# One gather of 1 KB rows for the first two edge sweeps of a graph network kernel, with the second half kept in edge order

### Which function is being tuned?

```python
def _L0_gnn_ref(h, w, src, dst, W1, b1, W2, b2, U1, c1, U2, c2):
    msg_in = jnp.concatenate([h[src], h[dst], w[:, None]], axis=1)
    msg = jax.nn.relu(msg_in @ W1 + b1) @ W2 + b2
    agg = jax.ops.segment_max(msg, dst, num_segments=n)
    ...
def _L1_gnn_ref(variables, factors, senders, receivers, Wm, bm, Wc, bc):
    x_i = variables[senders]
    x_j = factors[receivers]
    x = jnp.concatenate([x_i, x_j], axis=-1)
    msg = jax.nn.relu(x @ Wm + bm)
    agg = jax.ops.segment_sum(msg, senders, num_segments=variables.shape[0])
    ...
edge_index = jnp.stack([src, dst])
x = _layernorm(x + _L0_gnn_ref(x, edge_weight, src, dst, ...), axis=-1)
x = _layernorm(x + _L1_gnn_ref(x, L1_gnn_factors, src, dst, ...), axis=-1)
...
```

### Which lines change?

The two tables become the two halves of one table of 1 KB rows. Sweep one gathers whole rows, uses the first half, and stores the second half of each block in edge order to `factor_rows` in DRAM (256 KB a block, on SyncE's queue). Sweep two gathers nothing: SyncE's queue loads 256 KB of `factor_rows` a block, and neither GpSimd nor the index copies of ScalarE take part. Before GpSimd refills a slot in sweep one it waits for that slot's store too. The landing tiles are cut from the same SBUF area as before. Semaphores are also declared in another order, and some of the set-up's are given back; that part of the diff is left out here.

```diff
-        factor_d = dram("factor_table", [NP, F])
+        joint_d = dram("joint_table", [NP, 2 * F])
+        factor_d = joint_d[:, F:2 * F]
+        factor_rows_d = dram("factor_rows", [EP, F])
...
+        gath_flat = gath_all[:, :, :, :].rearrange("p s c f -> p (s c f)")
+        joint = [gath_flat[:, s * CT * 2 * F:(s + 1) * CT * 2 * F].rearrange("p (c f) -> p c f", f=2 * F) for s in range(SLOTS)]
+        factor = [gath_flat[:, s * CT * F:(s + 1) * CT * F].rearrange("p (c f) -> p c f", f=F) for s in range(SLOTS)]
...
-            to_d = {0: send_d, 2: att_d, 3: send_d, 4: send_d, 6: factor_d}.get(k)
+            to_d = {0: joint_d[:, 0:F], 2: att_d, 3: send_d, 4: send_d}.get(k)
...
-            table = factor_d if k == 2 else send_d
+            table, width = (joint_d, 2 * F) if k == 1 else (send_d, F)
+            landed = {1: joint, 2: factor}.get(k, gath)
...
                         pool.wait_ge(e_gath_free, 1)
                         pool.sem_inc(e_gath_free, -1)
-                        for c in range(CT):
-                            pool.indirect_dma_start(out=gath[s][:, c, 0:F], out_offset=None, in_=table[:, :],
+                        if k == 1 and not (isinstance(q, int) and q == 0):
+
+                            pool.wait_ge(factor_out[s], 16)
+                            pool.sem_inc(factor_out[s], -16)
+                        for c in range(CT):
+                            pool.indirect_dma_start(out=landed[s][:, c, 0:width], out_offset=None, in_=table[:, :],
                                                     in_offset=bass.IndirectOffsetOnAxis(ap=idx[s][:, c:c + 1], axis=0),
                                                     bounds_check=last_row, oob_is_err=False).then_inc(gathered[s], 16)
 
-                    steps(pool, NB, SLOTS, (0, gather))
+                    if k != 2:
+                        steps(pool, NB, SLOTS, (0, gather))
...
                             sp.dma_start(recv[s][:, :, :], first_d[part(q, s, SLOTS, EB), :].rearrange("(p c) f -> p c f", c=CT)).then_inc(recv_in[s], 16)
+                            if k == 2:
+
+                                sp.wait_ge(e_gath_free, 1)
+                                sp.sem_inc(e_gath_free, -1)
+                                sp.dma_start(factor[s][:, :, :], factor_rows_d[part(q, s, SLOTS, EB), :].rearrange("(p c) f -> p c f", c=CT)).then_inc(factor_in[s], 16)
...
+                    def keep_factor(q, s):
+
+                        sp.wait_ge(gathered[s], (q + 1) * (16 * CT) + 16 * CT * rounds * before)
+                        sp.dma_start(factor_rows_d[part(q, s, SLOTS, EB), :].rearrange("(p c) f -> p c f", c=CT), joint[s][:, :, F:2 * F]).then_inc(factor_out[s], 16)
...
-                    steps(sp, NB, SLOTS, (0, load), (5, store))
+                    steps(sp, NB, SLOTS, (0, load), *[(3, keep_factor)] * (k == 1), (5, store))
...
-                        pe.wait_ge(gathered[s], (q + 1) * (16 * CT) + 16 * CT * rounds * before)
-                        b, g = pre_ps[s % 2], gath[s]
+                        if k == 2:
+
+                            pe.wait_ge(factor_in[s], 16)
+                            pe.sem_inc(factor_in[s], -16)
+                        else:
+                            pe.wait_ge(gathered[s], (q + 1) * (16 * CT) + 16 * CT * rounds * before)
+                        b, g = pre_ps[s % 2], landed[s]
...
-                    steps(act, NB, SLOTS, (4, first), (0, indices), (7 if expands else 5, keep_rows))
+                    ahead = [(0, indices)] * (k != 2)
+                    steps(act, NB, SLOTS, (4, first), *ahead, (7 if expands else 5, keep_rows))
...
-            started["edge"] += 1
+            started["edge"] += k != 2
```

More of the change, by code:

```diff
@@ L197, in gnn_program @@
         e_gath_free = sem("e_gath_free")
+        factor_out = [sem(f"factor_out{s}") for s in range(SLOTS)]
+        factor_in = [sem(f"factor_in{s}") for s in range(SLOTS)]
         recv_in = [sem(f"recv_in{s}") for s in range(SLOTS)]
@@ L209, in gnn_program @@
         stored = [sem(f"stored{s}") for s in range(SLOTS)]
[L210 to L221, removed]
+        t_er_free = sem("t_er_free"); t_cb_free = sem("t_cb_free"); t_gath_free = sem("t_gath_free")
         e_idx_free = sem("e_idx_free")
@@ L265, in gnn_program @@
             found = xT[:, :].rearrange("p (t k) -> p t k", k=P)
[L267 to L277, removed]
@@ L278, in gnn_program, with psem @@
-            fac_turned = sem("fac_turned"); fac_tab = sem("fac_tab")
-            facT = sem("facT"); fac_bank_free = sem("fac_bank_free")
-            fac_stored = [sem(f"fac_stored{s}") for s in range(2)]
+            def psem(name):
+                return pctx.enter_context(nc.semaphore(name))
+            filled = psem("prep_filled"); zeroed = psem("prep_zeroed"); zero_ready = psem("prep_zero_ready")
+            loaded = psem("prep_loaded"); ident_done = sem("ident_done")
+            marked = psem("prep_marked"); written = psem("prep_written"); turned = psem("prep_turned")
@@ new lines, in gnn_program @@
+            rows_f_ready = psem("prep_rows_f_ready"); p_done = psem("p_done"); turn_free = psem("prep_turn_free")
+            dst_written = psem("prep_dst_written"); lasts_in = psem("prep_lasts_in"); tiles_ready = psem("prep_tiles_ready")
+            found_in = sem("prep_found_in"); start_ready = psem("prep_start_ready"); start_out = psem("prep_start_out")
+            start_written = psem("prep_start_written"); end_in = sem("prep_end_in"); back_ready = psem("prep_back_ready")
+            weights_in = psem("weights_in"); heads_ready = psem("prep_heads_ready"); dst_ready = psem("prep_dst_ready"); scores_ready = psem("prep_scores_ready")
@@ L282, in gnn_program @@
+            wm_in = psem("wm_in"); fac_in = [psem(f"fac_in{s}") for s in range(SLOTS)]
+            fac_last = same[0]; fac_last_ready = psem("fac_last_ready")
+            fac_turned = psem("fac_turned"); fac_tab = psem("fac_tab")
+            facT = psem("facT"); fac_bank_free = psem("fac_bank_free")
+            fac_stored = [psem(f"fac_stored{s}") for s in range(2)]
             full = (TC - 1) * P
@@ L472, in _ @@
                     v.wait_ge(loaded, 16 * (6 + TC))
+                    v.sem_inc(loaded, -16 * (6 + TC))
                     v.tensor_copy(dst_f[:, :, :], dst_r[:, :, :]).then_inc(v_done, 1)
@@ L519, in _ @@
                     v.wait_ge(lasts_in, 16)
+                    v.sem_inc(lasts_in, -16)
                     v.sem_inc(v_done, 1)
@@ L619, in _ @@
                     pe.sem_inc(turn_free, -2)
+        t_gathered = [sem(f"t_gathered{s}") for s in range(2 * STRETCH)]
+        t_idx = sem("t_idx")
+        t_marks = sem("t_marks")
+        t_er = sem("t_er")
+        t_em = sem("t_em")
+        t_last = sem("t_last")
+        t_carry = sem("t_carry")
+        t_dlast = sem("t_dlast")
+        t_dcarry = sem("t_dcarry")
+        t_sum = sem("t_sum")
+        t_weighted = sem("t_weighted")
+        t_scoreT = sem("t_scoreT")
+        t_lastT = sem("t_lastT")
+        t_carryT = sem("t_carryT")
+        t_dlastT = sem("t_dlastT")
+        t_dcarryT = sem("t_dcarryT")
+        t_sumT = sem("t_sumT")
+        t_below = sem("t_below")
+        t_exp_v = sem("t_exp_v")
+        t_exp_p = sem("t_exp_p")
         started = {"node": 0, "scatter": 0, "firsts": 0, "edge": 0}
@@ L1007, in gather @@
                         pool.sem_inc(e_gath_free, -1)
+                        if k == 1 and not (isinstance(q, int) and q == 0):
+                            pool.wait_ge(factor_out[s], 16)
+                            pool.sem_inc(factor_out[s], -16)
                         for c in range(CT):
-                            pool.indirect_dma_start(out=gath[s][:, c, 0:F], out_offset=None, in_=table[:, :],
+                            pool.indirect_dma_start(out=landed[s][:, c, 0:width], out_offset=None, in_=table[:, :],
                                                     in_offset=bass.IndirectOffsetOnAxis(ap=idx[s][:, c:c + 1], axis=0),
                                                     bounds_check=last_row, oob_is_err=False).then_inc(gathered[s], 16)
-                    steps(pool, NB, SLOTS, (0, gather))
+                    if k != 2:
+                        steps(pool, NB, SLOTS, (0, gather))
+                    if k == 1:
+                        for s in range(SLOTS):
+                            pool.wait_ge(factor_out[s], 16)
+                            pool.sem_inc(factor_out[s], -16)
                 @block.sync
```

### What did one profiled run look like?

One profiled execution on the slowest core, in us unless ns is written; L12 is line 12 of the kernel. 1 busy time (PEld: TensorE's weight loads), 2 busy tenths in 40 slices (PEclk: granted clock), 3 DMA queues, 4 the chain that ended last, 5 costly groups with the idle time before them and its releaser, 6 DMA issues. The chain is left out here.

```text
span 6875.3 us, 101303 instructions
## 1 busy us (share of the span) xinstructions
PE 3674.2 (53%) x19491; PEld 2944.2 (43%) x19491; DVE 2488.6 (36%) x4066; ACT 1436.9 (21%) x3267; POOL 4839.0 (70%) x4768
## 2 busy tenths in 40 slices
PE   1269889974655655554666666233333343333334
PEld 1145556553555555443655655223333332333332
DVE  4223333334333333343655555622222212222224
ACT  0012222221222222221222222111111111111111
POOL 1477777766777777766777776377777757777775
PEclk9689999987777778776777777655555565555556
DMA  9357777752777777626556655245555534555453
GB/s 336 120 159 199 197 199 198 199 156 69 183 183 182 185 186 181 162 81 143 163 158 164 168 162 156 72 121 126 126 126 126 126 89 123 126 126 126 126 126 76
DMA packets 1009622, 1035.77 MB, mean 151 GB/s; under 512 B 137921, under 2 KB 823526, under 8 KB 1006134
## 3 DMA queue, kind: packets, MB, share of 16 engines
q1 hardware_dynamic: 843652, 667.00, 34.5%
q0 software_dynamic: 148768, 306.17, 20.7%
q10 hardware_dynamic: 17052, 61.14, 2.4%
HBM read 662.20 MB, written 372.67 MB: 151 GB/s over the span
## 5 line engine op out<-in xcount | busy, mean ns | idle before, releaser
L1009 POOL DMA_INDIRECT gath<-sender_table,idx x2496 | 2512.2, 1007 | 802.5 <-issue 626.4
L1185 DVE TENSOR_TENSOR_SCAN scan<-meta,scan,bank 128x512 f32<-128x512 bf16 x624 | 798.7, 1280 | 2080.6 <-DVEq L1182 2080.2
L1068 PE MATMUL bank<-ident,gath 128*128 128x128 f32 x1664 | 464.1, 434 | 1371.3 <-DMA gath<-sender_table,idx 1371.3
L1009 POOL DMA_INDIRECT gath<-factor_table,idx x832 | 933.8, 1122 | 253.7 <-issue 228.7
L1228 POOL DMA_INDIRECT gath<-attention_table,idx x832 | 866.3, 1041 | 335.1 <-issue 201.1
L1075 PE MATMUL bank<-ident,gath 128*128 128x128 f32 x3328 | 807.4, 331 | 534.2 <-DMA gath<-factor_table,idx 433.7
L1068 PEld LDWEIGHTS bank<-ident,gath 128*128 128x128 f32 x1664 | 297.8, 217 | 1537.5 <-DMA gath<-sender_table,idx 1537.5
L1075 PEld LDWEIGHTS bank<-ident,gath 128*128 128x128 f32 x3328 | 614.6, 230 | 753.9 <-DMA gath<-factor_table,idx 501.4
L1132 ACT ACTIVATE rows<-bank 128x512 f32<-128x512 f32 x832 | 497.4, 598 | 1677.8 <-ACTq L1131 1616.5
L1076 PE MATMUL bank<-same,recv 128*128 128x128 f32 x3328 | 761.2, 317 | 0.0
L1094 PE MATMUL bank<-ident,scan 128*128 128x128 f32 x3328 | 724.6, 360 | 9.2 <-PEq L1092 6.4
(11 more groups left out here) (228 smaller groups left out, 4200.9 us busy)
## 6 DMA issues: line engine op xcount, KB each, us to landing
scan_rows<-rows SPq DMA_DIRECT2D x832, 256.0 KB
recv<-receiver_rows SPq DMA_DIRECT2D x624, 256.0 KB
meta<-edge_meta SPq DMA_DIRECT2D x416, 256.0 KB
meta<-edge_meta SPq DMA_DIRECT2D x624, 128.0 KB
attention_scan_rows<-rows SPq DMA_DIRECT2D x208, 264.0 KB
receiver_rows<-gath ACTq DMA_DIRECT2D x26, 2048.0 KB, 11.2
gath<-sender_table,idx POOLq DMA_INDIRECT x2496
gath<-factor_table,idx POOLq DMA_INDIRECT x832
```

The lines of the kernel that those rows point to most:

```text
L1009: pool.indirect_dma_start(out=gath[s][:, c, 0:F], out_offset=None, in_=table[:, :], in_offset=bass.IndirectOffsetOnAxis(ap=idx[s][:, c:c + ...
L1068: ins = pe.transpose(b[:, c * P:(c + 1) * P], g[:, c, 0:F], ident[:, :])
L1185: chain(v.tensor_tensor_scan(scan[s % 2][:, :], go_on, src, scan[1 - s % 2][:, EB - 1:EB], ALU.add if k == 1 else ALU.mult, ALU.max if k = ...
```

### How long did it take before?

| what | value |
|---|---|
| median of three runs | 6865.96 us (6863.49 to 6869.8) |
| profiled execution | 6877.09 us, its span 6875.3 us |
| busy over the span | PE 53%, PEld 43%, DVE 36%, ACT 21%, POOL 70% |
| 350 to 1290 us (sweep one) | PE busy 803.94 of 940.00 us, granted clock 0.90, DMA share 0.70, 192 GB/s |
| 1500 to 2860 us (mostly sweep two) | PE busy 762.41 of 1360.00 us, granted clock 0.76, DMA share 0.67, 164 GB/s |
| 4500 to 5500 us (a later sweep) | PE busy 378.06 of 1000.00 us, granted clock 0.50, DMA share 0.51, 126 GB/s |
| gathers from `sender_table`, all sweeps (L1009 POOL) | 2496, mean 1007 ns |
| gathers from `factor_table` (L1009 POOL) | 832, mean 1122 ns |

### What was expected?

The prediction took GpSimd's gather issue to bound both sweeps before, and the DMA engines to bound sweep one after. It summed 6866 - 310 (sweep two) + 165 (sweep one) to about 6720 us, 8 in 10 between 6540 and 6870.

### Faster or slower?

New time over old: 1.0222, so slower.

The kernel became slower: 7021.62 us median of 8 runs (7005.82 to 7027.23) against 6867.07 us before in the same session (6857.43 to 6872.06). The ratio is 1.0222, 95% interval 1.0211 to 1.0233. The predicted 6720 us and its range to 6870 us were missed on the slow side.

What follows compares the result with a forecast made beforehand.

Steps and rivals of the forecast that it cites:

- GpSimd's cost of a gather: Sweep one: GpSimd still issues as many gathers, so its 5.30 us a block stay with 1 KB rows.
- Sweep one as a DMA-bound sweep of 6.1 us: Sweep one: engines busy 5.4 to 5.9 us a block become the bound; 6.1 us taken, about 165 us lost.
- Sweep two's gain: Sweep two: without GpSimd's gathers, 5.71 us a block falls to 4.2 us, about 310 us gained.
- The bytes' floor of 3.5 to 4.0 us: Sweep two: 1.05 MB a block on SyncE's queue takes 3.5 to 4.0 us if the engines never idled.
- three blocks of loads ahead: Sweep two in the slower case: loads run three blocks ahead, holding 4.6 us a block, a 230 us gain.
- The way to slower: Contention and lower clock: sweep one 7.3 us a block (+415 us), sweep two 4.6 (-230 us), near 7050 us; slower overall 0.11.

### Why was the forecast wrong: the buffers' loop, not the bytes?

**The main cause.** The change made the kernel slower, 7021.62 us for 6867.07 us, because in sweep one each of the four landing slots now stays taken until the factor half in it has been stored, and SyncE issues that store late. The store needs only the landed rows, but on SyncE's in-order queue it stands behind the store of scan rows of three blocks earlier, which waits for TensorE and ScalarE to pass the slot's own block first, and behind the loads of three blocks later. One turn (gather, TensorE, ScalarE, the other store, the loads, the factor store and its landing, median 5.6 us) took 27.3 us for four blocks. Sweep one grew from 1104.4 to 1409.9 us; sweep two gave back 171.1 us. With the store issued one step earlier, ahead of that other store, and the same bytes, slots and waits, the kernel took 6726.96 us, 0.9809 of before; with the store taken from a tile that nobody refills it took 6710.71 us.

**GpSimd's cost of a gather: right.** It was forecast that GpSimd would need its 5.30 us a block whether rows have 512 B or 1 KB. With the wide gather and no factor store, sweep one ran at 5.28 us a block.

**Sweep one as a DMA-bound sweep of 6.1 us: the step that failed.** The forecast added the bytes, got 5.4 to 5.9 us of engine time a block and concluded that "the DMA engines become the bound". Measured, the busy time is a little less, 94.0% of 5.43 us = 5.1 us with the store issued earlier, since the 1 KB rows cost 1.7 us a block (30.7% of 5.43 us) and not up to 2.4 us. GpSimd's issue stayed the bound there, with 0.13 us a block lost. And in the changed kernel the engines were only 78.1% busy at 6.82 us a block, so bytes could not be what held it. The new wait of GpSimd, 190.8 us in 800 us, was in the diff as a wait on the store before a refill; the forecast gave it no term.

**Sweep two's gain: the mechanism right, its size about half.** It was forecast that losing the gathers would bring 5.71 us a block to 4.2 us, a gain of 310 us. The sweep came to 4.90 us and gained 171.1 us. The bytes' floor of 3.5 to 4.0 us was about right, if high: with eight slots in place of four, and the store of scan rows moved behind more loads, sweep two took 3.34 us a block at 98.8% DMA share, and the kernel 6675.64 us. What held it at 4.90 us was how far the loads ran ahead, with four slots and the store where it was: they landed after 6.1 us, and TensorE waited 190.9 us in 500 us for them. When a factor load was issued, ScalarE had only one or two earlier blocks still to start; with eight slots it had three or four. Moving the store one step later with four slots brought 31 us. How the rest divides between slots, place, unrolled loop and the clock, which rose from 0.83 to 1.00, stays open. The forecast named "three blocks of loads ahead" only in its slower case and priced it there at 4.6 us.

**The way to slower: its time near, its cause wrong.** It foresaw 7050 us from contention and a lower clock, with sweep one at 7.3 us and sweep two at 4.6 us a block; they came to 6.82 and 4.90 us. That its total was near is in part luck: it had 415 us of loss for 305.5 and 230 us of gain for 171.1, errors that partly cancel. The granted clock of 500 to 1300 us did fall, from 0.91 to 0.81. But that followed from the loop: with the same bytes and the store's source changed it was 0.94, with the store issued one step earlier 0.91. It did lengthen the turn: after an idle wait of 5.63 us TensorE ran at a granted 0.50, its 1.2 GHz level, and the first product of the block took 2.07 us, against 1.12 us at full clock. From that product to ScalarE's copy of the rows that the other store waits for it took 8.2 us, against 4.9 us for a block at full clock; so by an estimate some 3.3 of the 27.3 us of a turn are the clock's. The 24.0 us that are left, 6.0 us a block, would still be above GpSimd's 5.30 us.

### What carries over to other kernels?

When a change adds a second reader to a landing buffer, follow that buffer around: landing, every reader, the queue on which the last reader's transfer is issued and what stands ahead of it there, landing again; divided by the slots, that is a bound of its own, and it can bind while every engine has room. A store that needs only landed data belongs ahead of anything that waits for compute on an in-order queue. When an issuing engine is taken out of a loop, count the slots anew: with four, which had hidden behind GpSimd's 5.71 us, sweep two came to 4.90 us a block; with eight, and the store further behind the loads, to 3.34 us.

### What did the runs show of the hardware that was not expected?

- Gathers of 1 KB rows moved more bytes per busy time of the engines: 61.23 MB at 26.6% of 800 us is 288 GB/s, against 39.50 MB at 22.9% of 800 us, 216 GB/s, with 512 B rows; GpSimd's time per gather, 1019 ns and 1021 ns, hardly depends on it.
- The 16 DMA engines kept sweep one at GpSimd's pace with a share of 94% (the factor store issued one step earlier), and with eight slots in sweep two one queue alone reached 98.8% and 312 GB/s. The Trainium skill ("DMA: Bandwidth & Descriptors", section "Specifications") gives about 358 GB/s for a core's HBM traffic. The trace does not agree: in the set-up of the changed kernel, from 100 to 175 us, 29.18 MB were moved at a mean of 389 GB/s, 28.05 MB of them on ScalarE's queue, mostly stores of 2 MB to `receiver_rows` in DRAM; the measurement decides.
- Two stores of 256 KB on the same queue in the same stretch (500 to 1300 us of the changed kernel) landed after different times: the factor store after a median of 5.6 us, the store of scan rows after 3.1 us. In the turn that was followed the factor store was issued within 2.5 us behind 768 KB of other transfers, the store of scan rows after 10.3 us in which SyncE issued nothing; that this is the reason was not tested. By the fit in the Trainium skill ("DMA: Bandwidth & Descriptors", section "Anatomy of one DMA — SWDGE (gpsimd) path": 2.0 us and the bytes at 436 GB/s), which is for DMAs that GpSimd issues, an estimate would be 2.6 us. For the factor store the trace does not agree, 5.6 us measured on SyncE's queue, and the measurement decides. A loop through a buffer has to be summed with landings measured in their place.
